# Two reorderings in the attention loop of a fused attention and ternary-weight FFN kernel: the copy of the turned keys in ScalarE's queue, the first clip in VectorE's

### Which function is being tuned?

```
# gated linear attention, 8 heads, DK = DV = 128
q = l2norm(x @ Wq); k = l2norm(x @ Wk); v = x @ Wv; alpha = sigmoid(x @ Wg)
S_t = alpha_t[:, None] * S_{t-1} + k_t[:, None] * v_t[None, :]
o_t = S_t^T q_t
x = layernorm(x + o @ Wo)

# FFN with ternary weights and 8-bit activations (w1: 4096 x 1024, w2: 1024 x 4096)
act_quant(x):    scale = 127 / max|x| per row;  q = clip(round(x * scale), -128, 127) / scale
weight_quant(w): scale = 1 / mean|w|;           q = clip(round(w * scale), -1, 1) / scale
bitlinear(x, w, b) = act_quant(rmsnorm(x)) @ weight_quant(w).T + b
x = layernorm(x + bitlinear(gelu(bitlinear(x, w1, b1)), w2, b2))
```

### What was edited?

In ScalarE's loop `key_turned(u)`, the copy of the transposed keys from PSUM (L707), is called ahead of the first `scale_w` of the turn instead of behind it. In VectorE's loop the first `clip` of the turn, whose piece was rounded in the turn before, is called ahead of `score_mask` and `scan` instead of behind them. No instruction is added, removed or resized, and no wait is altered.

```diff
@@ scalar
                 if u + 2 < NU:
                     gate_log(u + 2)
+                if u >= 0:
+                    key_turned(u)
                 if jobs:
                     scale_w(jobs[0])
-                if u >= 0:
-                    key_turned(u)
                 if 0 <= u + 1 < NU:
                     key_square(u + 1)
@@ vector
                 if u == F1 + 1 or u == F2 + 1:
                     limits(0 if u == F1 + 1 else 1)
+                for i in jobs[0:1]:
+                    clip(i)
                 if u >= 0 and has_q(u):
                     score_mask(u)
                 if u + 2 < NU:
                     scan(u + 2)
-                for i in jobs[0:1]:
-                    clip(i)
                 if u >= 0:
                     for p in range(2):
                         add_state(u, p)
```

### What does the profiler show before the change?

One profiled execution on the slowest core, in us unless ns is written; L12 is line 12 of the kernel. 1 busy time (PEld: TensorE's weight loads), 2 busy tenths in 40 slices (PEclk: granted clock), 3 DMA queues, 4 the chain that ended last, 5 costly groups with the idle time before them and its releaser, 6 DMA issues.

```text
span 1028.7 us, 16901 instructions; the slowest of 8 cores (1014.2 to 1028.7 us)
## 1 busy us (share of the span) xinstructions
PE 852.4 (83%) x4692; PEld 397.5 (39%) x4692; DVE 734.1 (71%) x1453; ACT 502.5 (49%) x842; POOL 159.4 (15%) x196
## 2 busy tenths in 40 slices
PE   2994876777677777772398999999999999999996
PEld 0442343343334343331133444444444444444442
DVE  0035775776669686784368888889888888888882
ACT  0332866677667676671134453453453553443441
POOL 4000231323232333221100000000000000000000
PEclk9998888899899899996689999999999999999998
DMA  9999876688686747439513244245253254332142
GB/s 137 153 252 311 257 176 166 200 207 180 191 182 206 169 116 160 141 99 208 119 41 64 63 101 93 58 96 99 66 103 83 61 103 84 81 72 43 42 87 77
DMA packets 175404, 132.39 MB, mean 129 GB/s; under 512 B 146256, under 2 KB 153552, under 8 KB 175184
## 3 DMA queue, kind: packets, MB, share of 16 engines
q1 hardware_dynamic: 142032, 116.09, 43.0%
q0 software_dynamic: 33280, 15.21, 12.9%
HBM read 108.72 MB, written 12.58 MB: 118 GB/s over the span
## 4 chain that ended last, share of the span: by engine, by line
PE 56%; DMA 13%; issue 12%; DVE 8%; ACT 8%; DVEq 1%; POOL 1%; ACTq 1%; SPq 0%; POOLq 0%
PE pt L613 22%; PE ps L604 21%; DMA stg<-w1t 7%; PE ps L594 5%; PE ps L467 4%; DMA xT<-xdm 4%; DVE work L903 2%; PE ps L488 2%; ACT work L707 2%; ACT stg L730 2%; ACT work L662 2%; DMA xT<-od 1%; DVE work L914 1%; PE ps L539 1%; ACT work L677 1%
## 5 line engine op out<-in xcount | busy, mean ns | idle before, releaser
L604 PE MATMUL ps<-tern,xT 128*128 128x512 fp8e4 x1024 | 230.1, 384 | 18.0 <-DMA xT<-xT 11.6
L604 PEld LDWEIGHTS ps<-tern,xT 128*128 128x128 bf16 x1024 | 100.9, 99 | 142.8 <-issue 25.3
L613 PE MATMUL pt<-tern,vt 128*128 128x512 fp8e4 x512 | 111.8, 379 | 0.0
L442 POOL TENSOR_TENSOR work<-work,stg 128x1024 f32<-128x1024 f32 x16 | 38.0, 2374 | 453.1 <-DVE work L1040 453.1
L1058 DVE SCALAR_TENSOR_TENSOR vt<-ps,scp,stg 128x512 f32<-128x512 f32 x128 | 89.6, 741 | 17.3 <-PE ps L604 16.9
L930 DVE TENSOR_REDUCE wmp<-stg 128x1 f32<-128x1024 f32 x35 | 42.5, 1216 | 75.5 <-DMA stg<-w1t 75.5
L467 PE MATMUL ps<-xT,wts 128*128 128x512 bf16 (+1 forms) x320 | 81.3, 404 | 1.7 <-ACT vt L653 0.9
L455 PE MATMUL ps<-tern,xT 128*128 128x512 bf16 x288 | 65.8, 392 | 19.2 <-DMA xT<-xdm 16.8
L773 ACT ACTIVATE vt<-vt 128x1024 f32<-128x1024 f32 x64 | 66.1, 1053 | 31.7 <-DVE vt L1058 31.5
L418 POOL TENSOR_TENSOR work<-vt,work 128x512 bf16<-128x512 bf16 (+1 forms) x40 | 39.2, 980 | 255.0 <-ACT work L715 255.0
L1064 DVE TENSOR_REDUCE sct<-vt 128x1 f32<-128x1024 f32 x64 | 77.4, 1211 | 1.5 <-ACT vt L773 1.2
(11 more groups left out here) (125 smaller groups left out, 1343.2 us busy)
## 6 DMA issues: line engine op xcount, KB each, us to landing
stg<-w1t SPq DMA_DIRECT2D x64, 512.0 KB, 7.8
stg<-w2t SPq DMA_DIRECT2D x64, 512.0 KB, 4.4
wts<-xtm SPq DMA_DIRECT2D x16, 512.0 KB, 3.8
xT<-xdm POOLq DMA_DIRECT2D x4, 1024.0 KB, 34.1
od<-work SPq DMA_DIRECT2D x32, 128.0 KB, 4.6
out<-work SPq DMA_DIRECT2D x8, 512.0 KB, 2.9
out<-stg SPq DMA_DIRECT2D x8, 512.0 KB, 2.9
tern<-wv POOLq DMA_DIRECT2D x2, 1024.0 KB, 15.2
```

The costliest lines, as they stand in the source:

```text
L604: mm = pe.matmul(ps[s % 4][:, 0:512], N1T[t % 2][:, c * 128:(c + 1) * 128], tern[:, c * 4096 + s * 512:c * 4096 + (s + 1) * 512], start=(c ...
L613: mm = pe.matmul(ps_z[half], N2F[t % 2][bb][:, c2 % 8 * 128:(c2 % 8 + 1) * 128], tern[:, 32768 + c2 * 1024 + half * 512:32768 + c2 * 1024 ...
```

### How long did it take before?

| what | value |
|---|---|
| time, median of 3 | 1028.5 us |
| the profiled execution's own time | 1030.26 us |
| its span on the slowest core (core 3) | 1028.7 us |
| spans of the 8 cores | 1014.2 to 1028.7 us |
| busy share of the span | PE 83%, DVE 71%, ACT 49%, POOL 15% |
| chain that ended last | PE 56%, DMA 13%, issue 12%, DVE 8%, ACT 8% |

### What did the forecast say?

No engine was full; a loop of waits through all three paced each turn. 29 us gained, less 6 us for TensorE's lower clock and about 2 us for transfers, left 21 us: 1007 us, range 997 to 1018 us.

### What happened to the run time?

The kernel now needs 3.2% less time.

The kernel with both reorderings takes 996.66 us (median), against 1028.11 us before in the same series: ratio 0.9684, 95% interval 0.9662 to 0.9706, so 31.5 us less (32.5 us by the ratio). Times in this document are medians of all runs of a kernel, and ratios leave out the runs in which the cores of one die ran at a lower clock for longer (one of the four of this kernel). The prediction had said 1007 us with a range of 997 to 1018 us: the right way, too little, and just outside the range. The spans of the eight cores are now 986.9 to 994.9 us; the slowest is core 7, where it had been core 3.

A forecast was written before the change was run, and what follows sets the result against it.

The forecast's parts named there:

- a loop through all three engines: Attention loop: waits through three engines pace a turn; TensorE waits 60.5 us for L707, 33 times, behind rounding pass L730.
- The size of an ordinary turn: Attention loop: L903 starts 0.7 to 1.0 us sooner a turn; 0.8 us over 36 turns is 29 us.
- The deduction for the lower clock: Attention loop: some 7 turns where TensorE at its lower clock sets the pace itself; 6 us taken off.
- the clip must leave the stretch between scan and state addition: VectorE: clip goes ahead of the mask, filling 0.63 us of idle before the scan, so L903 can start sooner.
- a clip of about 1.1 us: VectorE ahead of the mask: clip's 0.67 us can become about 1.1 us beside GpSimd; scan may slip 0.1 to 0.4 us.
- The term for transfers: Attention loop: staged weights must come faster, so about 2 us of the gain is taken off.
- wait of 5.16 us: ScalarE's rounding pass: transfers of staged weights already held up one pass by 5.16 us before the change.

### Why the prediction fell short

The outcome is 31.5 us faster. Its main cause is that the copy of the turned keys L707 no longer stands behind the rounding pass L730: moved alone it made the kernel about 25 us faster (ratio 0.9758), 23.0 us of loop time a core in ordinary turns. The rest is the earlier clip in two turns, which has two transfers of weight pieces issued 3.8 us sooner and so ends most of the wait for them. With the clip moved in just those two turns beside the copy the kernel took 995.94 us, the time of the full change.

1. **That the copy L707 sits in a loop through all three engines, behind a pass that nothing of the turn needs.** Right. The transposed keys were there long before: in a turn of the kernel before, in which the copy started at 410.10 us, TensorE had transposed them here:

```profile
407.81 0.40 PE L499 MATMUL pt<-c_iden,work 128*128 128x128 bf16 x4
```

TensorE waited 64.1 us for the copy on core 3 before and 18.8 us after. The gain of the loop reached the end of the kernel nearly whole: on core 3 the loop ended 41.7 us sooner and the span was 40.7 us shorter; on the mean of the eight cores the loop was 34.1 us shorter and the span 30.9 us, since in the profiled execution the loop began 1.7 us later and what follows it took 1.5 us longer.

2. **The size of an ordinary turn: 0.7 to 1.0 us, 29 us over 36 turns less 6 us for turns at TensorE's lower clock.** Right in what a turn is worth: the 32 turns outside the four intervals in which a weight piece came late (from turn 5 to 7 and 15 to 17, an interval being the time from one L707 to the next) gave 24.3 us a core, 0.76 us each. The deduction for the lower clock was too large: 32 turns at 0.8 us are 25.6 us, and only 1.3 us of that is missing, not 6 us. By single turns of one head (median over the cores, turns 29 to 34), before, copy alone, both:

| turn | before | copy alone | both |
|---|---|---|---|
| 29 to 30 | 10.30 | 9.55 | 9.72 |
| 30 to 31 | 8.10 | 7.13 | 7.10 |
| 31 to 32 | 9.02 | 8.49 | 7.98 |
| 32 to 33 | 8.59 | 8.06 | 8.03 |
| 33 to 34 | 8.88 | 7.84 | 8.20 |
| sum | 44.89 | 41.07 | 41.03 |

3. **That the clip must leave the stretch between scan and state addition for the gain to come.** Wrong as to where its worth lies. It does give 0.5 us in one turn of a head (31 to 32), but takes 0.36 us back in another (33 to 34) and 0.17 us at 29 to 30, and the sum is the same with the clip left where it was. A cost that comes with it is in VectorE's clips: ahead of the mask the clip often stands beside GpSimd's L418 and L393, and its mean duration on core 3 rose from 0.811 us to 1.089 us, 16 to 18 us of VectorE's time over the 64 clips. It is the place that does this: the mean was 0.812 us with the copy alone moved and 1.116 us with the clip alone moved. That this cost is what cancels the gain is an argument from the turn below; no run took the cost away. The prediction had expected a clip of about 1.1 us there, and missed what it costs when two stand together. The groups of the clip between 110 and 470 us on core 3 (xcount, busy us, mean ns, idle before; two of the 64 clips of the kernel before fall behind this window), first the kernel before, then the one after:

```profile
L949 DVE TENSOR_SCALAR tern<-stg 128x1024 fp8e4<-128x1024 int32 x62 | 50.1, 811 | 0.0
```

```profile
L949 DVE TENSOR_SCALAR tern<-stg 128x1024 fp8e4<-128x1024 int32 x64 | 67.5, 1089 | 0.0
```

And a turn of the kernel after in which VectorE, not the copy, now sets the pace (core 3, timeline):

```profile
370.27 2.52 DVE L949 TENSOR_SCALAR tern<-stg 128x1024 fp8e4<-128x1024 int32 x2
...
370.76 1.49 POOL L393 TENSOR_TENSOR work<-work 128x512 bf16<-128x512 f32 x1
...
372.72 0.68 DVE L877 TENSOR_TENSOR work<-ps,c_tri 128x512 bf16<-128x512 f32 x1
...
373.32 1.22 DVE L851 TENSOR_TENSOR_SCAN work<-below,work 128x520 f32<-128x520 f32 x1
373.33 0.38 PE L539 MATMUL ps<-work 128*128 128x128 bf16 x4
...
374.47 0.31 DVE L903 SCALAR_TENSOR_TENSOR work<-work,ps 128x128 f32<-128x128 f32 x1
```

Two clips take 2.52 us, mask and scan follow with no idle time, and the state addition waits for VectorE itself. The Trainium skill, "SBUF — State Buffer", section "Who interferes with whom", has VectorE's tensor_scalar as an operation that can run in a mode which takes the port pair shared with GpSimd; whichever of the two issues first holds the pair for its whole instruction, and the other is blocked. The trace agrees in so far as both take longer side by side (the two clips 1.07 and 1.52 us against 0.67 us alone, L393 1.49 against 1.03 us); it does not show which of them was blocked.

4. **The term for transfers: 2 us lost, since the pieces must come faster.** This is the step that failed, with the wrong sign. The four intervals about the late pieces gave 9.8 us a core, where four gains of 0.8 us less this term make 1.2 us, and 16.4 us on core 3, which had been the slowest. By the traces the loop gained 34.1 us a core where 21 us were forecast: 8.6 us of the 13 us between lie in these four intervals, 4.7 us in the deduction for the lower clock of step 2. I had read the wait of 5.16 us at the rounding pass as a shortage of transfer rate. It was a transfer issued late: its buffer was given back by a clip that stood behind a scan, and before the scan VectorE had been idle for 2.79 us. Over all cores and both places such a transfer lasted 8.6 us (6.5 to 11.0 us) and was issued 6.0 us before its piece was needed; with the clip ahead of the scan it lasted as long and was issued 9.8 us before. Moving only that clip, in turns 5 and 15, took 6.5 per mille off the time (ratio 0.9935), and the waits fell from 1.5 to 10.2 us a core to 0 to 2.5 us.

5. **A late piece in front of the copy.** I named the 5.16 us but did not follow them: in the kernel before TensorE stood idle for 7.21 us at L539 in that turn, waiting for the copy behind the late pass. With the copy alone moved ahead this interval became 6.15 us shorter, but the next 2.9 us longer, since the key square then waited behind the same piece. So the wait moved to the next instruction of the queue that another engine needed; it went only when the transfer itself was issued sooner.

Why such a transfer lasts 8 to 9 us stays open. I had suspected the weight loads of GpSimd's queue that go ahead of it, but the transfer lasted as long when it was issued 1.78 us after the first of them as at 5.79 us, and no run moved or removed those loads. They do take most of the DMA engines' time between 148 and 160 us on core 3 of the kernel before (packets, MB, share of the 16 engines; q0 has the weights, q1 the staged pieces and the attention output):

```profile
q0 software_dynamic: 2767, 0.70, 66.7%
q1 hardware_dynamic: 297, 1.09, 29.5%
```

The weights came in packets of 253 bytes on average and took 66.7% of the engines' time for 0.70 MB; the other queue took 29.5% for 1.09 MB. The Trainium skill, "DMA: Bandwidth & Descriptors", section "Why small descriptors are slow (HBM only)", tells of a fixed cost for each packet, 27% at 256 bytes by its figures. The trace agrees in direction: per megabyte the small packets took 3.5 times the time. But it compares two kinds of queue, one of which also converts from f32 to bf16, so it does not show what the packet size alone costs.

### What carries over to other kernels?

In a loop with in-order queues, look for what stands ahead of the instruction that another engine waits for and is itself needed by no one in that turn; up to its full duration can be gained, here 0.76 us a turn from a pass of 1.13 us. For each wait for a transfer, find the instruction that gave its buffer back and what held that instruction up, before putting the wait down to transfer rate: a consumer moved ahead is also a transfer issued sooner. Compare how long before its need a transfer is issued with how long it lasts, over all cores: here the first grew from 6.0 to 9.8 us and the second stayed at 8.6 us, while core 3 by itself (11.0 to 6.7 us) suggested a faster transfer. And look at which turns make the slowest core the slowest; here four intervals of 39 held over a quarter of the gain.

### What did the runs show that I had not expected?

Three kernels with different places of the clips (all 35 moved; all but those of two turns, where the copy stayed too; only those of two turns) have the same time within their intervals: ratios 0.9684, 0.9691 and 0.9710. And TensorE's lower clock, which falls in some turns of every trace (8 matmuls of a projection in 3.4 to 3.6 us instead of 1.9), was little touched by the shorter idle times: the projections (L467, L477, L488) took 218.0 us before and 213.4 us after on core 3, 215.3 and 218.3 us on core 7.
